# Windowed attention on one core: the normalisation shared between GpSimd and VectorE, x formed two steps ahead, the bias as a row of the values, eight more one-hot groups kept

### Which function is being tuned?

```python
for inds in inds_list:                       # four sorted orders
    neigh = gather(feats, inds)              # windows of ten
    gf = concatenate([center, neigh - center], axis=-1)
...
x16 = x.astype(float16).astype(float32)
qh = x16.reshape(B * N, k, nheads, headdim)
scores = einsum('bihd,bjhd->bhij', qh, qh) / sqrt(headdim)
attn = softmax(scores, axis=-1)
out = einsum('bhij,bjhd->bihd', attn, qh).reshape(B * N, k, total)
fused = out @ W_lin.T + b_lin
...
h1 = einsum('oc,bnkc->bonk', W_conv1, g1)
feats1 = lrelu(instance_norm(h1, (2, 3))).max(axis=-1)
```

### What was edited?

Normalisations are done by VectorE in odd steps and in those whose place in the queue falls in a one-hot step, by GpSimd in the others. x has three buffers and is formed two steps ahead. The bias is no longer a matmul into the central term: the values get one more row that holds it, and the transposed weights one more row of ones. In the first pass, eight more one-hot groups are stored; in the second pass VectorE makes eight groups instead of sixteen, the other eight are loaded. TensorE transposes at the end of the one-hot steps and of the steps right after them. The central term's matmuls are split by tiles instead of by operand.

```diff
+CONTRACT = COLS + SPAN + 1
+KEPT = 24
...
-        xq = sb("xq", [128, 2, (BH - 1) * ROWS + 128], F16)
+        xq = sb("xq", [128, 3, (BH - 1) * ROWS + 128], F16)
...
-            return p < 2 and 6 <= t < 6 + NT * BH
+            return p == 0 and 6 <= t < 6 + NT * BH or p == 1 and 6 <= t < 14
+
+        def late_turn(p, t):
+
+            return t < STEPS and (sorting(p, t) or sorting(p, t - 1))
...
+        def on_vector(p, t):
+
+            return t + 2 < STEPS and sorting(p, t + 2) or t % 2 == 1
+
+        SHARE = list(itertools.accumulate((on_vector(p, t) for p in range(len(PASSES)) for t in range(STEPS)), initial=0))
+
+        def normalised(eng, s):
+
+            if s >= 0 and SHARE[s + 1] > SHARE[s]:
+                eng.wait_ge(S["a_vector"], SHARE[s + 1])
+            elif s >= 0:
+                eng.wait_ge(S["a_pool"], s + 1 - SHARE[s + 1])
...
-                sp.dma_start(val[:, s % SLOTS, 0:w], value_dram[p][:, G * t:G * t + SPAN, :])\
+                sp.dma_start(val[0:CONTRACT - 1, s % SLOTS, 0:w], value_dram[p][:, G * t:G * t + SPAN, :])\
                     .then_inc(S[f"value_in{s % SLOTS}"], 16)
+                if p == HALVES and t < SLOTS:
+                    bias_in(1, s % SLOTS)
...
                         if p == 0 and t == 9 + j:
-                            perm_out(j)
+                            perm_out(8 + j)
                         if p == 2 and t == (j if j < 8 else j + 4):
-                            perm_in(j)
+                            perm_in(8 + j)
+                    if p == 0 and 1 <= t < 9:
+                        perm_out(t - 1)
+                    if p == 1 and 12 <= t < 20:
+                        perm_in(t - 12)
...
             def normalise(p, t, k):
+                if on_vector(p, t):
+                    return
...
-                if t + 1 < STEPS:
-                    form_x(p, t + 1, 1 - k)
-                elif t + 1 == STEPS and p + 1 < len(PASSES):
-                    form_x(p + 1, 0, 1 - k)
+                if t + 2 < STEPS:
+                    form_x(p, t + 2)
+                elif t < STEPS and p + 1 < len(PASSES):
+                    form_x(p + 1, t + 2 - STEPS)
                 behind(normalise, p, t - 2, k)
...
-                    if part == 0:
-                        nc.tensor.matmul(bank[7][:, :], ones[:, :], window(bias[l][:, :], 0, [[0, 4], [1, 128]]),
-                                         start=True, stop=False, skip_group_check=True)
-                    for i in range(tiles):
+                    for i in range(tiles // 2 * part, tiles // 2 * (part + 1)):
                         n = slice(128 * (tiles * g + i), 128 * (tiles * g + i) + 128)
-                        f, weights = ((cen32[:, n], wcen[l]), (F[:, n], wdif[l]))[part]
-                        ins = nc.tensor.matmul(bank[7][:, w * i:w * i + w], f, weights[:, :], start=False, stop=part == 1,
-                                               skip_group_check=True)
+                        nc.tensor.matmul(bank[7][:, w * i:w * i + w], cen32[:, n], wcen[l][:, :], start=True, stop=False)
+                        ins = nc.tensor.matmul(bank[7][:, w * i:w * i + w], F[:, n], wdif[l][:, :], start=False, stop=True)
...
-                if t >= STEPS or not sorting(p, t):
+                if not late_turn(p, t):
                     behind(turn, p, t - 3, 1 - k)
                 behind(products, p, t - 4, k)
 
             def close(p, t, k):
-                behind(turn, p, t - 3, 1 - k)
+                if late_turn(p, t):
+                    behind(turn, p, t - 3, 1 - k)
...
+            def normalise(p, t, k):
+
+                if not on_vector(p, t):
+                    return
+                s = STEPS * p + t
+                dve.wait_ge(S["r_ready"], s + 1)
+                freed(dve, s, "aT_psum")
+                v.tensor_tensor(by_head(at[0:ROWS, k, :]), by_head(ex[0:ROWS, k, :]),
+                                spread(heads(rs[0:ROWS, k, :]), SPAN), ALU.mult).then_inc(S["a_vector"], 1)
...
                 if late:
                     behind(exp_sum, p, t - 2, k)
+                else:
+                    behind(normalise, p, t - 2, k)
 
             def close(p, t, k):
 
-                behind(exp_factor, p, t - 2, k)
+                if sorting(p, t):
+                    behind(exp_factor, p, t - 2, k)
+                    behind(normalise, p, t - 2, k)
...
-                    for j in range(NT * BH):
+                    for j in range(NT * BH if p == 0 else 8):
                         plan.setdefault(6 + j, []).append(lambda j=j: one_hots(p + 1, j))
```

More of the change, by code:

```diff
@@ L88, in constants @@
         "c_edge": all_rows(edge3),
-        "c_points": np.tile(np.pad(ind, ((0, SPAN - G), (0, 0))), (1, BH)).astype(np.float32),
+        "c_points": np.tile(np.concatenate([ind, np.zeros((SPAN - G, ROWS)), np.ones((1, ROWS))]), (1, BH)).astype(np.float32),
         "c_zero": np.zeros((16, BH * max(OUTS)), np.float32),
@@ L116, in build @@
         split_dram = nc.dram_tensor("split_scratch", (2, 2, B * N), F32, kind="Internal").ap()
-        perm_dram = nc.dram_tensor("perm_scratch", (NT * BH, 128, M * N), F16, kind="Internal").ap()
+        perm_dram = nc.dram_tensor("perm_scratch", (KEPT, 128, M * N), F16, kind="Internal").ap()
         value_dram = [nc.dram_tensor(f"value_scratch{q}", (HEADS + 1, SW, BH * OUTS[PASSES[q][1]]), F32, kind="Internal").ap()
@@ L139, in build @@
         bias = [sb(f"bias{l}", [1, 128], F32) for l in range(2)]
-        ones = sb("ones", [1, 128], F32)
         eps_col = sb("eps_col", [128, 1], F32)
@@ L170, in build @@
         at = sb("at", [128, 2, BH * COLS], F32)
-        atT = sb("atT", [COLS + SPAN, 2, BH * ROWS], F32)
+        atT = sb("atT", [CONTRACT, 2, BH * ROWS], F32)
         wlin = [at[0:64, l, 0:256] for l in range(2)]
         wconvT = [atT[0:64, l, 0:128] for l in range(2)]
-        val = sb("val", [COLS + SPAN, SLOTS, BH * 64], F32)
+        val = sb("val", [CONTRACT, SLOTS, BH * 64], F32)
         stage = sb("stage", [128, 2, 512], F32)
@@ L270, in build @@
             "cen_done z_psum z_ready unit_psum unit_sb unit_dve unit_out0 unit_out1 unit_out2 unit_out3 first_out0 first_out1 first_out2 first_out3 first_out4 value_in0 value_in1 value_in2 value_in3 "
-            "x_main edge_done x_ready sc_ready mx_done shifted e_ready sum_done r_ready a_ready aT_psum aT_sb "
-            "y_psum ymax_done z_pad z_out0 z_out1 "
+            "x_main edge_done x_ready sc_ready mx_done shifted e_ready sum_done r_ready a_pool a_vector aT_psum aT_sb "
+            "y_psum ymax_done z_pad bias_in0 bias_in1 bias_in2 bias_in3 z_out0 z_out1 "
             "var_ready std_ready "
@@ L298, in pipeline @@
                         work()
-                if close and t < STEPS and sorting(p, t):
+                if close and t < STEPS:
                     close(p, t, (p + t) % 2)
         def sorting(p, t):
-            return p < 2 and 6 <= t < 6 + NT * BH
+            return p == 0 and 6 <= t < 6 + NT * BH or p == 1 and 6 <= t < 14
+        def late_turn(p, t):
+            return t < STEPS and (sorting(p, t) or sorting(p, t - 1))
         def behind(stage, p, t, k):
@@ L330, in build @@
         PREP = 33
+        MADE = 3 * NT * BH - 8
         UNIT_AT = 21
@@ L507, in perm_out @@
             def perm_out(j):
-                n = NT * BH + j
+                n = 8 + j
                 sp.wait_ge(S["onehot"], n + 1)
@@ L512, in perm_out, with perm_in @@
                     .then_inc(S[f"perm_out{n % 8}"], 16)
-            def perm_in(j):
-                n = 3 * NT * BH + j
+            def perm_in(i):
+                n = MADE + i
                 sp.wait_ge(S["sorted_psum"], n - 7)
-                sp.wait_ge(S[f"perm_out{n % 8}"], 32)
-                sp.dma_start(perm[:, n % 8, :, :].rearrange("p m r -> p (m r)"), perm_dram[j])\
+                sp.wait_ge(S[f"perm_out{n % 8}"], 48)
+                sp.dma_start(perm[:, n % 8, :, :].rearrange("p m r -> p (m r)"), perm_dram[i])\
                     .then_inc(S[f"perm_in{n % 8}"], 16)
@@ L541, in window_in, with bias_in @@
                 freed(sp, s, "y_psum", SLOTS)
-                sp.dma_start(val[:, s % SLOTS, 0:w], value_dram[p][:, G * t:G * t + SPAN, :])\
+                sp.dma_start(val[0:CONTRACT - 1, s % SLOTS, 0:w], value_dram[p][:, G * t:G * t + SPAN, :])\
                     .then_inc(S[f"value_in{s % SLOTS}"], 16)
+                if p == HALVES and t < SLOTS:
+                    bias_in(1, s % SLOTS)
+            def bias_in(l, slot):
+                sp.dma_start(val[CONTRACT - 1:CONTRACT, slot, 0:BH * OUTS[l]].rearrange("p (a c) -> p a c", c=128),
+                             window(bias[l][:, :], 0, [[0, BH * OUTS[l] // 128], [1, 128]])).then_inc(S[f"bias_in{slot}"], 16)
             def ffn_weights(k):
@@ L561, in attention_weights @@
                 sp.dma_start(causal, d["c_causal"]).then_inc(S["bind_in"], 16)
+            sp.wait_ge(S["fold_taken"], 4)
```

(44 more changed lines are left out.)

### What did one profiled run look like?

How to read it: one execution, slowest core, us unless ns; L and a number is a source line. 1 busy time by engine, 2 the same in 40 slices (tenths; PEclk the granted TensorE clock), 3 DMA queues, 4 the chain that set the end, 5 groups by cost and what they waited for, 6 DMA issues and landing times.

```text
span 635.0 us, 15652 instructions
## 1 busy us (share of the span) xinstructions
PE 500.4 (79%) x5307; PEld 319.5 (50%) x5312; DVE 484.8 (76%) x1566; ACT 346.9 (55%) x741; POOL 380.9 (60%) x460
## 2 busy tenths in 40 slices
PE   1777773659878977898798689999777877987967
PEld 1632330236434745464466456667655555655645
DVE  7887599947997756979875696788579688878852
ACT  7459894843574644534455464546445364565242
POOL 9530595055556867646577675777576978876100
PEclk9999996977997988889899999999998787998979
DMA  3200431230754342122016375853634521111000
GB/s 82 35 18 22 156 102 26 49 93 27 257 220 156 104 89 46 33 61 65 18 44 155 79 241 159 241 165 102 152 82 144 173 68 34 50 42 43 15 0 34
DMA packets 51470, 58.42 MB, mean 92 GB/s; under 512 B 8406, under 2 KB 41084, under 8 KB 51368
## 3 DMA queue, kind: packets, MB, share of 16 engines
q1 hardware_dynamic: 39892, 49.45, 27.6%
q10 hardware_dynamic: 10464, 7.77, 3.9%
q0 software_dynamic: 1040, 0.24, 0.3%
HBM read 32.64 MB, written 17.19 MB: 78 GB/s over the span
## 4 chain that ended last, share of the span: by engine, by line
POOL 35%; issue 20%; PE 19%; DVE 16%; SPq 4%; DMA 3%; ACT 2%; POOLq 0%; DVEq 0%; ACTq 0%
POOL xq L665 18%; POOL at L683 14%; DVE arena L1409 4%; PE bank L1179 3%; PE bank L1191 3%; DVE arena L1430 3%; PE bank L1159 2%; PE bank L1005 2%; SPq L411 2%; PE bank L1151 1%; DMA arena<-split_scratch 1%; PE bank L1014 1%; PE bank L1021 1%; ACT atT L890 1%; PE bank L1167 1%
## 5 line engine op out<-in xcount | busy, mean ns | idle before, releaser
L683 POOL TENSOR_TENSOR at<-ex,rs 120x336 f32<-120x336 f32 x172 | 130.5, 758 | 141.0 <-DVE rs L1552 140.0
L665 POOL TENSOR_TENSOR xq<-arena 128x480 f16<-128x480 f32 x172 | 177.8, 1034 | 26.3 <-ACT arena L753 20.4
L882 ACT ACTIVATE ex<-bank 120x336 f32<-120x336 f32 x172 | 77.4, 450 | 184.3 <-PE bank L1167 121.7
L1541 DVE TENSOR_REDUCE mx<-bank 120x16 bf16<-120x336 f32 x172 | 85.3, 496 | 99.5 <-PE bank L1159 98.9
L1179 PE MATMUL bank<-ident,at 120*84 120x120 f32 x688 | 108.9, 284 | 29.4 <-POOL at L683 28.9
L890 ACT COPY atT<-bank 84x480 f32<-84x480 f32 x172 | 95.3, 554 | 34.8 <-PE bank L1179 34.1
L1191 PE MATMUL bank<-atT,val 105*32 105x120 f32 (+1 forms) x1376 | 95.2, 292 | 20.0 <-ACT atT L890 13.1
L1179 PEld LDWEIGHTS bank<-ident,at 120*84 120x84 f32 x688 | 73.1, 127 | 60.2 <-POOL at L683 53.0
L1159 PE MATMUL bank<-arena,xq 128*128 128x84 f16 x1376 | 89.8, 212 | 11.9 <-DMA arena<-arena 5.6
L1159 PEld LDWEIGHTS bank<-arena,xq 128*128 128x128 f16 x1376 | 77.3, 103 | 28.2 <-POOL xq L665 12.4
L1545 DVE TENSOR_REDUCE sm<-ex 120x16 f32<-120x336 f32 x172 | 84.7, 492 | 0.0
(11 more groups left out here) (207 smaller groups left out, 639.0 us busy)
## 6 DMA issues: line engine op xcount, KB each, us to landing
val<-value_scratch SPq DMA_DIRECT2D x86, 105.0 KB
perm_scratch<-arena SPq DMA_DIRECT2D x16, 512.0 KB, 3.4
arena<-perm_scratch SPq DMA_DIRECT2D x16, 512.0 KB, 7.6
val<-value_scratch SPq DMA_DIRECT2D x86, 52.5 KB
arena<-split_scratch SPq DMA_DIRECT2D x8, 512.0 KB, 5.4
arena<-arena SPq DMA_DIRECT2D x48, 66.0 KB
value_scratch<-stage ACTq DMA_DIRECT2D x10, 256.0 KB, 4.9
arena<-FX SPq DMA_DIRECT2D x32, 64.0 KB, 2.0
```

What stands on the lines that cost most here:

```text
L665: ins = g.tensor_tensor(out, src, cen, ALU.subtract)
L683: g.tensor_tensor(by_head(at[0:ROWS, k, :]), by_head(ex[0:ROWS, k, :]), spread(heads(rs[0:ROWS, k, :]), SPAN), ALU.mult).then_inc(S["a_rea ...
L882: nc.scalar.activation(ex[0:ROWS, k, :], bank[k][0:ROWS, 0:BH * COLS], ACT.Exp, scale=HEAD_SCALE)\
L1541: v.tensor_reduce(heads(mx[0:ROWS, k, :]), score_columns(k), AX.X, ALU.max).then_inc(S["mx_done"], 1)
```

### What were the times without the change?

| | before |
|---|---|
| time, median of 3 (lowest to highest) | 637.05 us (636.95 to 637.36) |
| the profiled execution: its time, its span | 636.79 us, 635.0 us |
| TensorE busy | 500.4 us, 79% |
| VectorE busy | 484.8 us, 76% |
| GpSimd busy | 380.9 us, 60% |
| ScalarE busy | 346.9 us, 55% |
| normalisation on GpSimd (line 683) | 172 times, 130.5 us |
| x on GpSimd (line 665) | 172 times, 177.8 us |

### Did it help?

Slower: a run takes 2.7% more time than it did.

The changed kernel takes 652.91 us (median of four runs, 647.94 to 653.21) against 637.2 us before: a ratio of 1.0266, 95% interval 1.022 to 1.0312. By the ratio it is slower by 2.7%; the medians lie 15.7 us apart. The profiled execution took 653.21 us, its span is 651.0 us.

What follows compares the result with a forecast made beforehand. The 172 attention steps, handed round between GpSimd, VectorE and TensorE, were taken to set the end; +4 +2 -4 -5 -4 -1 = -8 us, 2 kept back, from 637.2 us gave 631 us, 624 to 639 in 8 of 10 cases.

Steps and rivals of the forecast that it cites:

- The 24 normalisations of one-hot steps: One-hot steps, VectorE full: 24 x 0.45 = 11 us added, 0.3 us back in each from one-hots, 7 us; net +4.
- The other odd steps: Odd steps without one-hots, VectorE near full: +2 us for lost room, -4 for shorter hand-over and x formed early.
- 0.45 us each on VectorE: Estimated time of each of about 98 normalisations moved to VectorE, from the 492 ns sum over the same 120x336 tile.
- Loaded one-hots: Second pass: eight one-hot groups loaded instead of made; steps fall from about 2.9 us on VectorE to some 2.3: -5 us.
- bias matmuls: Twelve bias matmul pieces vanish, 692 ns each at the median; ten in or beside the steps, 6.9 us, counted as -4.
- edges of x: Turns between passes: five edge pieces of x formed a step earlier, -1 us.
- new waits on the load queue: 2 us of the summed gain of 8 kept back for new waits on the load queue.
- The strongest way to the other side: One-hots no faster, 11 us whole; odd steps cost 7; 10 gained, 2 for the queue: 647 us; slower given 0.19.

### Why was the prediction wrong?

The forecast was 631 us, 6 us faster; the kernel takes 652.9 us, 15.7 us more than before and slower by 2.7% (2.2 to 3.1). **The main cause: 96 of 172 normalisations were moved to VectorE, whose queue is full in the one-hot steps and nearly full in many odd ones, and which GpSimd's x holds up. With those 96 back on GpSimd and all else of the change kept, the kernel takes 615.6 us.** The move costs some 37 us, and the rest of the change gains some 20.

- *The 24 normalisations of one-hot steps cost 11 us, and the one-hots give 7 back, since GpSimd forms x at another time.* This step failed, in sign. x did move to another time, but in 16 of the 24 steps to one wholly under the one-hots: four of them went from 1.70 to 1.91 us instead of down. Such a step grew from 2.92 to 3.73 us, and these 24 normalisations cost about 17 us (2.7%: with only them back on GpSimd the kernel takes 635.7 us), not 4. That the collision is the lever was right in kind and shown: where a wait held x back until VectorE's normalisation was done, the one-hots fell to 1.13 us, the step to 2.96 us with the normalisation still in it, and 12 of the 17 us came back. The forecast assumed the good timing without looking at what would release x: the score matmuls, which end just after the one-hots have begun (in such a step x began 0.36 us behind them).

- *The other odd steps: 2 us lost for room on VectorE, 4 gained by a shorter hand-over and x formed early.* This failed too: the 72 normalisations of odd steps cost about 20 us (3.1%). The prediction itself called VectorE near full there, and priced that at 2 us. What it cost depended on the room: steps 0 to 5 of the third pass, where VectorE had been busy for 88% of the time, took 13.8 us with three normalisations on VectorE against 12.2 with all on GpSimd; steps 28 to 35, where it had been busy for 77% and TensorE all the time, took 18.8 with four of them and with none. The hand-over became longer, 1.05 us at the median from the reciprocal's end to the normalisation's instead of 0.83, as the normalisation stands behind the statistics and maxima of the output in VectorE's order. Put right behind the reciprocal, it ran beside more of x, and the kernel took 644.1 us instead of 635.7 with the odd steps alone. With x kept away from it, its mean fell from 736 to 538 ns, and in the stretches without one-hots of the first three passes (up to step 35) 7.4 of the 11.9 us lost there came back; but with GpSimd's order changed for it, some 4 us were lost again elsewhere, and the kernel took 632.6 us. How much of the 20 us is the collision and how much the added work stays open.

- *0.45 us each on VectorE, about 98 of them.* There are 96, and 0.50 us is what one takes alone: too low, but by little. As 42 of them began while an x ran, the 96 lasted 0.685 us on average, and that had no term in the sum.

- *Loaded one-hots -5, bias matmuls -4, edges of x -1, new waits on the load queue +2: -8 together.* Right in sign, and less than half of it: everything but the move gained 3.1%, about 20 us. The first term was about right: the eight steps of the second pass whose one-hots are now loaded went from 23.6 to 18.1 us, and to 16.9 with all normalisations on GpSimd. The second was too small: the five steps that had held bias matmuls went from 24.5 to 15.2 us together with all on GpSimd, the longest of them from 6.49 to 2.92; how much of that is the matmuls, the order of the central term or the place of the transposes was not separated. A third part had no term: steps 22 to 27 of the first two passes fell from 30.9 us, at a granted clock of 0.78, to 24.3 with all on GpSimd, at 1.00 (the 2.4 GHz level). In the eight steps ahead of these, TensorE had been busy for 73 and 78% of the time in the kernel before, and for 70 and 94% with all on GpSimd; what of the change brought the clock back is not shown. The edges of x and the waits on the load queue were not measured by themselves.

- The strongest way to the other side (one-hots no faster, VectorE full in the odd steps: 647 us) was the right story. That its sum comes close to the 652.9 us is in part luck: it had 11 us for the one-hot steps, which cost 17 as their one-hots became slower, and 7 for the odd ones, which cost 20, against a gain of 8 that came to 20.

The Trainium skill, *GPSIMD Engine Reference*, section 1 (Specifications), says that GpSimd's interfaces to SBUF are shared with VectorE, and that contention arises with VectorE's instructions in a two-port mode or with two SBUF inputs. The trace agrees: the f16 one-hots (1.13 to 1.91 us for four) and the two-input normalisation (0.50 to as much as 1.33 us) stretch beside x, and the sum over the same tile, which has one input, stays at 0.49 to 0.50 us where at least 0.4 us of an x lies beside it. The Trainium skill, *VectorE: DVE Perf Modes*, section on the TRN2 errata, gives an fp32 addition of two tensors of N elements as (N + 151)/0.96 ns; for the 336 elements of this multiplication that is an estimate of 507 ns. The 54 normalisations that no x held up took 496 to 509 ns.

### What carries over to other kernels?

Work taken from one engine and given to another is only free as far as the receiving engine is idle in those very steps: add up its durations from one step's first instruction to the next, and if they fill the step, what is added comes out at the end unless something else shrinks, however long the other engine had been waited for. Price it also by what runs beside it: look for what releases the other engine's next instruction, since taking work out of a queue moves all that stands behind it. Before giving up such a change, time it without its dearest part: here the rest gained about 20 us, and one line hid it.

### What did the runs show of the hardware?

An operation of GpSimd and one of VectorE that both work in SBUF can hold each other up, where VectorE's is the two-input normalisation or an f16 one-hot. VectorE's normalisation on the 120x336 tile took 0.50 us alone and up to 1.33 us; this line of the kernel after gives shortest, median, longest:

```profile
L1595 DVE TENSOR_TENSOR at<-ex,rs x96: 496/508/1331, 139.6 to 604.7; 120x336 f32<-120x336 f32 x96
```

Who pays is decided by who began first. All engines' timeline after, of a step in which the normalisation began first, and of one in which x did:

```profile
155.11 0.51 DVE L1595 TENSOR_TENSOR at<-ex,rs 120x336 f32<-120x336 f32 x1
155.20 1.29 POOL L698 TENSOR_TENSOR xq<-arena 128x480 f16<-128x480 f32 x1 [3.92 <-PE bank L1191]
...
260.10 1.03 POOL L698 TENSOR_TENSOR xq<-arena 128x480 f16<-128x480 f32 x1
...
260.53 0.97 DVE L1595 TENSOR_TENSOR at<-ex,rs 120x336 f32<-120x336 f32 x1
```

In the kernel after, each of the 42 normalisations that began while an x ran with more than 0.14 us to go ended 0.36 to 0.37 us after that x, whatever was left of it, and 40 of those x took 1.02 to 1.04 us, their usual time. Each of the 14 x that began while a normalisation ran ended 0.88 to 0.89 us after that normalisation and took 1.20 to 1.35 us instead of 1.03. By these times the second is not slowed in proportion; it waits until the first has ended. The one-hots do the same one by one: in one one-hot step of the kernel after, three of the four take 0.34 or 0.35 us, and the one that began 0.16 us behind x takes 1.12. Beside VectorE's instructions on PSUM, x took 1.03 us and delayed none of them.
